# ScalarE takes over the half-precision casts and half of the normalized image in a fused attention kernel

### What does this kernel compute?

```python
qkv = einsum('bchw,oc->bohw', gn(x), w_qkv) + b_qkv
qkv = depthwise_conv3x3(qkv, w_dw) + b_dw
q, k, v = split(qkv, 3)                       # each reshaped to (b, heads, hd, h*w)
q, k = l2norm(q, axis=2), l2norm(k, axis=2)
attn = softmax(einsum('bhdn,bhdm->bhnm', q, k) * temperature)
out = einsum('bhnm,bhdm->bhdn', attn, v)
x = x + einsum('bchw,oc->bohw', out, w_proj) + b_proj
```

### What was edited?

ScalarE makes the second half (`k` = 1) of the normalized image, and VectorE only the first. The two casts to half precision of each q and k block leave `normalize` on VectorE and become `cast` on ScalarE, at the end of `plan()`'s lap j for block j-2. VectorE still computes `lo`, which waits for `hi`.

```diff
-    def vector(self, dve):
+    def vector(self, dve, known=None):
...
-        then(dve.scalar_tensor_tensor(self.shift[:, :], gm, -1.0, self.scale[:, :], ALU.mult, ALU.mult))
+        ins = dve.scalar_tensor_tensor(self.shift[:, :], gm, -1.0, self.scale[:, :], ALU.mult, ALU.mult)
+        if known:
+            ins.then_inc(known, 1)
+            dve.wait_ge(known, 1)
+        else:
+            then(ins)
...
                 yield "attend", range(g, g + behind)
                 g += behind
+                if j >= 2:
+                    yield "cast", j - 2
...
+                def cast(j):
+                    if j >= 1:
+                        act.wait_ge(parts_stored, 32 * j)
+                    for i in range(2):
+                        cols = slice(i * HALF, (i + 1) * HALF)
+                        act.wait_ge(unit, 2 * j + i + 1)
+                        act.activation(hi[:, cols], qkv[:, j % QB, cols], ACT.Copy).then_inc(hi_ready, 1)
...
                     elif what == "norm":
                         gn.scalar(act)
+                        act.wait_ge(scaled_by, 1)
+                        act.activation(x[:, 1, :], x[:, 1, :], ACT.Identity, bias=gn.shift[:, 1:2], scale=gn.scale[:, 1:2]
+                                       ).then_inc(x_norm, 1)
...
+                    elif what == "cast":
+                        cast(arg)
...
-                gn.vector(dve)
-                for k in range(NCB):
-                    dve.tensor_scalar(x[:, k, :], x[:, k, :], gn.scale[:, k:k + 1], gn.shift[:, k:k + 1],
-                                      ALU.mult, ALU.add).then_inc(x_norm, 1)
+                gn.vector(dve, scaled_by)
+                dve.tensor_scalar(x[:, 0, :], x[:, 0, :], gn.scale[:, 0:1], gn.shift[:, 0:1],
+                                  ALU.mult, ALU.add).then_inc(x_norm, 1)
...
                     if j >= 1:
                         dve.wait_ge(parts_stored, 32 * j)
-                    for i in range(2):
-                        cols = slice(i * HALF, (i + 1) * HALF)
-                        dve.wait_ge(unit, 2 * j + i + 1)
-                        dve.tensor_copy(hi[:, cols], qkv[:, j % QB, cols]).then_inc(hi_ready, 1)
```

More of the change, by code:

```diff
@@ L1269, in layer1_project @@
         att = Attention(ph, keep, dram, b - 1, units, 2, 1)
+        scaled_by = ph.sem("scaled_by")
         w_loaded, x_norm, border = ph.sem("w_loaded"), ph.sem("x_norm"), ph.sem("border")
@@ L1490, in _ @@
                         first_taps(arg)
-                    else:
+                    elif what == "square":
                         lengths(arg)
```

### Where does the old version spend its time?

How to read it: one execution, slowest core, us unless ns; L and a number is a source line. 1 busy time by engine, 2 the same in 40 slices (tenths; PEclk the granted TensorE clock), 3 DMA queues, 4 the chain that set the end, 5 groups by cost and what they waited for, 6 DMA issues and landing times. The chain is left out here.

```text
span 7104.9 us, 89087 instructions
## 1 busy us (share of the span) xinstructions
PE 5542.4 (78%) x35324; PEld 2235.5 (31%) x35324; DVE 5207.1 (73%) x3696; ACT 4029.2 (57%) x3932; POOL 1837.3 (26%) x838
## 2 busy tenths in 40 slices
PE   6322216876999988776999898677999898689997
PEld 2000002232333333232333333222333333235565
DVE  6899988876999887867999878867999779700001
ACT  3422211336888744336888745346888645377774
POOL 0365530002555500002555500003555400000000
PEclk8555557877999998777999998778999999799998
DMA  3433330235333232434433222534333321512223
GB/s 106 160 108 102 112 121 20 61 114 178 118 122 122 73 118 52 122 111 171 131 112 127 90 90 55 137 116 158 122 123 122 129 63 39 145 30 33 39 35 78
DMA packets 223331, 722.41 MB, mean 102 GB/s; under 512 B 43948, under 2 KB 51576, under 8 KB 201304
## 3 DMA queue, kind: packets, MB, share of 16 engines
q1 hardware_dynamic: 207312, 656.88, 30.8%
q10 hardware_dynamic: 15592, 59.74, 2.7%
HBM read 507.29 MB, written 209.19 MB: 101 GB/s over the span
## 5 line engine op out<-in xcount | busy, mean ns | idle before, releaser
L707 ACT ACTIVATE mix_p<-mix_ps_s,keep_temp 128x1024 f32<-128x1024 f32 x1664 | 1998.3, 1202 | 586.8 <-PE mix_ps_s L675 336.6
L1022 DVE TENSOR_TENSOR_SCAN mix_h<-mix_da,mix_carry,mix_ps_dbu 128x1024 f32<-128x1024 f32 x768 | 1802.0, 2346 | 146.9 <-ACT mix_da L959 68.8
L989 POOL TENSOR_TENSOR mix_hc<-mix_h,mix_bc 128x1024 f32<-128x1024 f32 x576 | 1359.9, 2361 | 964.9 <-DVE mix_ps_dbu L1006 959.1
L675 PE MATMUL mix_ps_s<-mix_q,mix_k 96*64 96x512 f16 x9216 | 1196.9, 381 | 111.6 <-DMA mix_v<-scratch_v 111.5
L688 PE MATMUL mix_ps_o<-mix_p,mix_v 128*64 128x512 f32 x4608 | 1185.4, 593 | 12.5 <-ACT mix_o L731 12.5
L959 ACT ACTIVATE mix_da<-image_or_replicas,keep_a 128x1024 f32<-128x1024 f32 x768 | 874.9, 1141 | 511.4 <-DVE mix_h L1022 509.3
L989 POOL TENSOR_TENSOR mix_hc<-mix_h,batch_bc 128x1024 f32<-128x1024 f32 x192 | 452.9, 2359 | 2231.1 <-DVE mix_ps_dbu L1006 2196.7
L934 PE MATMUL mix_ps_y<-mix_hc,keep_sel 128*32 128x512 f32 x3072 | 463.3, 714 | 592.4 <-POOL mix_hc L989 592.4
L675 PEld LDWEIGHTS mix_ps_s<-mix_q,mix_k 96*64 96x64 f16 x9216 | 506.7, 109 | 1088.6 <-issue 639.1
L1615 DVE SCALAR_TENSOR_TENSOR l1pre_qkv<-l1pre_pad,keep_dw,l1pre_qkv 96x2048 f32<-96x2048 f32 x354 | 812.2, 2338 | 3.5
L1006 DVE TENSOR_TENSOR mix_ps_dbu<-image_or_replicas,mix_bc 128x1024 f32<-128x1024 f32 x576 | 710.8, 1234 | 62.7 <-DVE mix_h L1022 3.6
(11 more groups left out here) (180 smaller groups left out, 5161.2 us busy)
## 6 DMA issues: line engine op xcount, KB each, us to landing
image_or_replicas<-scratch_delta SPq DMA_DIRECT2D x192, 512.0 KB, 6.2
image_or_replicas<-scratch_du SPq DMA_DIRECT2D x192, 512.0 KB, 7.0
mix_bc<-scratch_bc SPq DMA_DIRECT2D x96, 512.0 KB, 5.7
scratch_u<-l0pre_u_conv SPq DMA_DIRECT2D x12, 2048.0 KB, 6.3
scratch_z<-l0pre_z_silu ACTq DMA_DIRECT2D x48, 512.0 KB, 4.7
mix_u<-scratch_u SPq DMA_DIRECT2D x192, 128.0 KB, 3.0
scratch_y<-mix_y SPq DMA_DIRECT2D x192, 128.0 KB, 2.4
l0post_y_in<-scratch_y SPq DMA_DIRECT2D x24, 1024.0 KB, 6.3
```

Source lines behind the costliest of these rows:

```text
L675: mm = pe.matmul(self.s_ps[keys * 64:(keys + 1) * 64, g % self.s_bufs, cols], self.k[:, kv, t * 128 + keys * 64:t * 128 + (keys + 1) * 64] ...
L707: act.activation(self.p[:, g % 3, :], self.s_ps[:, g % self.s_bufs, :], ACT.Exp, bias=self.keep["temp"][:, 1, h:h + 1], scale=self.keep["t ...
L989: pool.tensor_tensor(hc[:, s % RC, :], h[:, s % RH, :], bc[q][:, 1, :], ALU.mult).then_inc(hc_ready, 1)
L1022: dve.tensor_tensor_scan(h[:, s % RH, :], da[:, s % RD, :], dbu[:, :], carry[:, col:col + 1], ALU.mult, ALU.add).then_inc(h_ready, 1)
```

### How long did it take before?

| | us |
|---|---|
| median of 3 (lowest to highest) | 7105.68 (7100.73 to 7108.71) |
| profiled execution: its time / its span | 7106.72 / 7104.9 |
| PE busy | 5542.4 (78%) |
| DVE busy | 5207.1 (73%) |
| ACT busy | 4029.2 (57%) |
| POOL busy | 1837.3 (26%) |

### What was predicted before the run?

The prediction took ScalarE with TensorE as a chain just as long as VectorE's, without idle time where the casts stand: 20 + 3 x 13.6 = 61, less about 4 for the image, +57 us, so 7162 us, range 7136 to 7182.

### Did it help?

| | before | after |
|---|---|---|
| median of 4, us | 7107.19 | 7169.01 |
| lowest to highest | 7100.73 to 7108.87 | 7163.26 to 7173.32 |
| profiled execution: its time / its span | 7106.72 / 7104.9 | 7173.32 / 7171.1 |

A forecast was written before the change was run, and what follows sets the result against it.

The forecast's parts named there:

- Casts behind a full lap: q, k, v stage, end of ScalarE's lap: no idle time there, so two casts lengthen each lap by about 3.8 us.
- Prices: ScalarE's new work: two casts about 3.8 us by the squares' rate, its half of the image about 3.7 us.
- Order on one engine: ScalarE's lap: the next block's squares come behind the casts, and TensorE waits for the squares; about 3.8 us per lap.
- Batch 0: Fourth `lo` moves from about 1432 to 1453, so the last convolution starts 20 us late and ends the stage.
- Batches 1 to 3: Third `lo` comes late, partly absorbed and partly given back: 13.6 us lost in each batch, before the image.
- The idle time of 8.8 us ahead of the lengths: VectorE in batches 1 to 3: its wait for the lengths absorbs part of the 24.7 us delay, leaving 16.
- the fourth block: Batches 1 to 3: this block finds ScalarE free and gives 2.3 us back.
- the shift of the third `lo`: Batches 1 to 3: `lo` moves from 2908.0 to 2932.7, 24.7 us late, from laps longer by 7.6 plus 1.9.
- The strongest way to the other side: Casts find gaps in ScalarE, laps keep their length, VectorE gains 38 us and 4 for the image: 7064 us; faster 5%.

### Why the prediction held, and where it was off

The measured loss is 62 us (7107.19 to 7169.01, ratio 1.0089, interval 1.0077 to 1.0101). Its main cause is the place of the casts: the last work of ScalarE's lap, ahead of the next block's squares and behind everything else. With the same casts on ScalarE moved into the middle of its lap the kernel took 7098.74 us, beside 7106.12 for the kernel before.

**Casts behind a full lap.** The prediction said that ScalarE has no idle time where the casts stand, so that they lengthen its lap by 3.8 us and hold up VectorE. Both were shown apart. Work of the same size at the same place, for which nobody waits, cost 45 us (7151.44 us); a mark at that place, for which VectorE waits with its own casts kept, cost 29 us (7134.84). TensorE's idle time ahead of the squares grew from 108.9 to 153.8 us with the change, and to 153.8 again with the useless work alone. One reading was a little off: the squares do not everywhere start the moment the work ahead of them ends. In the third lap of batch 1 ScalarE spent 1.84 us ahead of them on issuing four DMAs of an attention output, and the cast came behind the same gap, now 1.90 us.

**Prices.** A cast was priced at 1.9 us from the squares' rate and took 1.896; the pair took 3.70 us where 3.8 was put. By the Trainium skill, "ScalarE: Activation LUTs", section "What ACT_TABLE_LOAD costs", an activation without operand pointers takes 186 ns and 0.833 ns per column, and two in a row overlap by some 93 ns. An estimate from these figures of that page is 1.89 us for one cast of 2048 columns and 3.69 us for a pair; the trace agrees, with 1.896 and 3.70 us. ScalarE's half of the image was put at 3.7 us and took 3.80; the first tap came 0.7, 1.0, 0.5 and 1.8 us sooner after the stage's start in batches 0 to 3, where about 1 was forecast.

**Order on one engine.** That the squares would wait behind the casts rests on ScalarE working in the order of its program. In batch 0 it did: block 1 was convolved by 1276.1 us when block 0's casts ran from 1297.27 to 1300.97 us, and its squares started at 1300.87. The Trainium skill, "PSUM — Partial Sum Buffer", section "Engine vs sequencer instructions", calls ScalarE's queue strict first in, first out; the trace agrees.

**Batch 0.** The fourth `lo` was forecast for 1453 us and came at 1453.66, in a stage that had begun 1.5 us later than before. So near a hit is in part luck: counted from the stage's start it came 0.8 us sooner than forecast, of which the quicker image is 0.7. The stage grew by 19.9 us, where 20 less about 1 was forecast.

**Batches 1 to 3: the term that was off.** The prediction put 13.6 us per batch before the image, so 12.6 with it. The stage grew by 13.4, 14.8 and 14.4 us. The idle time of 8.8 us ahead of the lengths was absorbed as forecast, and the fourth block gave back 2.28 us. What was too small is the shift of the third `lo`: 24.7 us forecast, and 26.6, 27.1 and 26.6 measured from the first tap in batches 1 to 3. The prediction let only the casts lengthen a lap, by 3.8 us each. In batch 1 the two laps ahead of the third cast grew by 3.9 and 5.5 us. The pair of casts makes 3.6 us of each and the first sums of squares 0.9; the lap's first projection, eight matmuls, became 0.6 us shorter in the one (6.39 to 5.82) and 0.8 longer in the other (6.29 to 7.12). That accounts for 1.8 of the missing 1.9 us. At the end of that stage some 1 us of it was won back, an estimate from these terms: 26.6 less 8.9 at the lengths, 2.3 at the fourth block and 1.0 at the image leaves 14.4, and the stage grew by 13.4.

The first sums of squares in batch 1 before, in its first and its second lap:

```profile
2756.06 1.94 PE L1453 MATMUL l1pre_ps_ss<-l1pre_sq,keep_head_sum 96*32 96x512 f32 x8 [2.33 <-ACT l1pre_sq L1536]
...
2811.80 1.06 PE L1453 MATMUL l1pre_ps_ss<-l1pre_sq,keep_head_sum 96*32 96x512 f32 x8 [2.33 <-ACT l1pre_sq L1536]
```

and after, in its second lap:

```profile
2837.22 1.94 PE L1461 MATMUL l1pre_ps_ss<-l1pre_sq,keep_head_sum 96*32 96x512 f32 x8 [5.93 <-ACT l1pre_sq L1552]
```

The clock of the two stretches of 4 us in the second lap, before (columns: stretch, its length, busy time and count of PE, PEld, DVE, ACT, POOL, granted clock, DMA share, GB/s):

```profile
2810.00:2814.00 4.00, 1.06 (x8) 0.16 (x8) 4.00 (x2) 3.63 (x4) 0.00 (x0) 0.99 0.00 0
```

and after:

```profile
2836.00:2840.00 4.00, 1.94 (x8) 0.20 (x8) 3.96 (x3) 3.05 (x4) 0.00 (x0) 0.50 0.94 276
```

The same eight matmuls took 1.06 us at the clock of 2.4 GHz (0.99 granted) and 1.94 us at 1.2 GHz (0.50): 0.9 us more before the second half of the squares can start. In the second and third laps of batches 1 to 3 they took 1.06 to 1.07 us in all six laps before and with the casts moved earlier, 2.33 us after TensorE's last work, and 1.93 to 1.94 us in all six laps after the change (5.93 us idle) and with useless work in the casts' place (6.07 us idle). The idle time alone does not settle the level, as the first lap before shows: 2.33 us, and 1.94 all the same. No run has the casts without the lower clock, so how much of the missing 1 to 2 us per batch the clock makes stays open.

**The strongest way to the other side.** The prediction priced it at 7064 us: the casts find gaps on ScalarE, and VectorE gains its 38 us and 4 for the image. The condition was tried, and the price was wrong. With the casts in ScalarE's gaps the kernel took 7098.74 us, 7 under the kernel before and not clear of it (0.9982 to 1.0001). And with no casts on any engine it took 7102.44 us: VectorE's 38 us brought 4, and by an estimate some 9 to 12 without the clearing of `hi` that this kernel added at the start of three stages. VectorE does not set the length of its laps; the chain of ScalarE and TensorE does, and what VectorE saves it spends waiting for the lengths (58.6 us before, 82.2 without casts) and, in batch 0, for the filter taps (1.9 and 8.8). The prediction said as much of the two chains in its first sentence and then priced the other side as if VectorE's busy time counted in full.

### What carries over to other kernels?

Before work is moved to a less busy engine, look at its timeline where the moved work would stand: an engine that is 57% busy over the span can have no gap just there, and whatever comes behind in its program is late by the whole of the work. An operation that another engine waits for belongs where its input becomes ready, between pieces of work whose consumer has buffers ahead, and not at the end of the lap. And price first what the unloaded engine would gain by leaving the work out altogether: here that was 4 us of 38 as measured, and some 9 to 12 with the clearing that came with it taken off.

### What did the runs show of the hardware?

The eight matmuls over the squares took 1.06 to 1.07 us (granted clock 0.99) in all six second and third laps where TensorE had been idle for 2.33 us ahead of them, and 1.93 to 1.94 us (0.50) in all six where it had been idle for 5.93 us. In a first lap they took 1.94 us after 2.33 us of idle time, so the wait alone does not tell the level. A pair of casts of 1.9 us each put among attention steps of 1.73 us lengthened the two laps looked at by 0.7 and 0.4 us, not by 3.7, since ScalarE had 0.52 us free in every step and caught up. A small copy on VectorE lasted as long as the memset that GpSimd ran beside it: 3.51 us beside one of 3.52 us, 0.89 beside one of 0.91, and 0.17 us where none ran beside it.
